# Plain layer re-pipelined, residual base written by accumulating transfers, image-row products interleaved

### What is the reference?

```python
# h: [32, 165, 192], 36 patches + class token + 128 text rows each; 5280 rows of 192
h = concat([patch_tokens(x), txt], axis=1)
h = h + linear_attention(layernorm(h))            # "h1" in the kernel
z = layernorm(h)                                  # input of the feed-forward block, h is its residual base
y = z + softmax_attention(ln(z)) @ out_w.T + b    # "x1"
y = y + gelu(y @ mlp_w1 + mlp_b1) @ mlp_w2 + mlp_b2   # plain layer, hidden 768
xm = ln(y)
logits = xm @ gate_w.T + gate_b                   # 4 experts, the best 2 with softmax weights
moe = sum over e of comb[..., e] * (gelu(xm @ exp_w1[e] + exp_b1[e]) @ exp_w2[e] + exp_b2[e])
return h + y + moe
```

### What was edited?

Four things change.

1. The residual base. `h1` is stored into `out` by the attention stage; `X2` and `HH` go, the sum is made in place in `X` (four buffers instead of three), and GpSimd adds `X` to `out` with an accumulating DMA per group.
2. The order of the plain layer. The transposes of the next group come right behind `up`; `down` 0 waits for block k of `GL` ahead of product k; the normed rows are transposed behind `down` 1; the gate products and prefix sums go to free columns of the banks of `down` instead of `up`'s. VectorE writes the normed rows ahead of blocks 4 and 5.
3. The routing of a group runs one group later, `R` has three buffers instead of two, and GpSimd's scatters are cut into parts of 2, 2 and 4. The first plan covers one group less.
4. In the attention stage the products for the image rows (64 output columns for each image) alternate between the two images.

```diff
-XBUF = 3
+XBUF = 4
+RBUF = 3
-EARLY_GROUPS = GROUPS - 4
+EARLY_GROUPS = GROUPS - 5
...
-    h1d = nc.dram_tensor("h1_scratch", [B, S, D], F32, kind="Internal").ap()
+    h1_out = out[0:ROWS, :].rearrange("(b s) d -> b s d", s=S)
...
# SyncE
-        for n in range(GROUPS - 2):
-            step(n)
+        for n in range(XBUF, GROUPS):
+            sp.wait_ge(z2_ready, n - XBUF + 1)
+            sp.wait_ge(base_stored[n % XBUF], 16 * (n // XBUF))
+            load_x(n)
...
# GpSimd
-        def acc(n):
-            pool.wait_ge(hh_in, n * 16 + 16)
-            nc.gpsimd.tensor_tensor(HH[:, :, :], X2[:, :, :], HH[:, :, :], ALU.add).then_inc(acc_init, 1)
+        def rows_to_out(n):
+            nc.gpsimd.dma_start(out[n * GT:n * GT + GT, :].rearrange("(a p) d -> p a d", p=TB), X[:, n % XBUF, :, :],
+                                accum_op=ALU.add).then_inc(base_stored[n % XBUF], 16)
...
-        def routed(n):
-            pool.wait_ge(var2_ready, n + 1)
-            nc.gpsimd.tensor_tensor(rs2[:, :], ve2[:, :], eps_half[0:TB, 0:TG], ALU.pow).then_inc(rstd2_ready, 1)
-            acc(n)
-            if n > 0:
-                scatter(n - 1, (n - 1) % 2)
-            lexp(n)
+        def step(n):
+            if n > 0:
+                rstd2(n - 1)
+                rows_to_out(n - 1)
+            if n > 2:
+                scatter(n - 3, range(4, 6))
+            if n > 1:
+                lexp(n - 2)
+            if n > 2:
+                scatter(n - 3, range(6, 8))
+            if n > 1:
+                scatter(n - 2, range(0, 4))
...
         add_tile(0)
-        scatter(GROUPS - 1, (GROUPS - 1) % 2)
-        for i in range(1, TILES):
+        scatter(GROUPS - 2)
+        lexp(GROUPS - 1)
+        add_tile(1)
+        scatter(GROUPS - 1)
+        for i in range(2, TILES):
             add_tile(i)
...
# ScalarE, step: gate_input(n - 1) moves behind token_high(n + 1)
...
# VectorE, step
-            mlp_hidden(n, range(2, KH))
+            mlp_hidden(n, (2, 3))
             if later:
                 x2_normed(n - 1)
-            else:
-                w1_low(NF - 1)
-            if n > 1:
-                weights(n - 2)
-                positions(n - 2)
-            if n - 2 == EARLY_GROUPS - 1:
-                plan_early()
-            if 1 <= n < NF:
-                w2_low(n)
-            if later:
-                routing(n - 1)
+            mlp_hidden(n, (4, 5))
             if n + 1 < GROUPS:
                 token_low(n + 1, (n + 1) % 2)
             else:
                 row_low(0)
                 row_meta(0, 0, 0)
-            if later:
-                prefix_read(n - 1)
+            if n == 0:
+                w1_low(NF - 1)
+            if 1 <= n < NF:
+                w2_low(n)
+            if n - 3 == EARLY_GROUPS - 1:
+                plan_early()
+            if n > 1:
+                routing(n - 2)
+                weights(n - 2)
+                prefix_read(n - 2)
+                positions(n - 2)
...
# TensorE, attention stage (lin_v and lin_m alike)
-            for b in range(2):
-                for k in range(2):
+            for k in range(2):
+                for b in range(2):
                     last = mm(PS[64 * b:64 * b + 64, 7, 0:D], XAT[0:KA[k], k, b, P:D], wva[0:KA[k], k, :], k == 0, k == 1)
...
# lin_tokens: the image products of both images move behind b == 1
+                for c in range(2):
+                    mm(image_out[c], MT[:, c, q], VL[:, c, :], True, False)
+                for c in range(2):
+                    own = slice(64 * c, 64 * c + NIMG)
+                    last = mm(image_out[c], MI[own, q], VL[own, 2, :], False, True)
...
# TensorE, plain layer
             for t in ts:
                 bank = PS[0:TB, 4 + t, :]
-                if t == 0:
-                    pe.wait_ge(hid_ready, s * KH + KH + 3)
                 pe.wait_ge(down_read, s * TG + t + 1)
                 for k in range(KH):
+                    if t == 0:
+                        pe.wait_ge(hid_ready, s * KH + k + 1 + 3)
                     mm(bank[:, 0:2 * D], gh[:, k, TB * t:TB * t + TB], w(k, 2 * D), k == 0, False)
...
-            down(n, GH[0], GL[0], mlp_w2, b2r[:, 0, :], (0,))
-            if later:
-                gated_T(n - 1, 1 - at)
-            down(n, GH[0], GL[0], mlp_w2, b2r[:, 0, :], (1,))
-            if later:
-                gate(n - 1, n)
             if n + 1 < GROUPS:
                 tokens_in(n + 1)
             else:
                 rows_T(0)
+            if n > 2:
+                pe.wait_ge(prefix_read_done, n - 2)
+            down(n, GH[0], GL[0], mlp_w2, b2r[:, 0, :], (0, 1))
+            if later:
+                gated_T(n - 1)
             down(n, GH[0], GL[0], mlp_w2, b2r[:, 0, :], (2,))
             if later:
-                prefix(n - 1, n)
+                gate(n - 1, n)
+            if n > 1:
+                prefix(n - 2, n)
             down(n, GH[0], GL[0], mlp_w2, b2r[:, 0, :], (3,))
```

More of the change, by code:

```diff
@@ L278, in build_program @@
     earlier_f = ZF[0:TB, 0, 0:TB]
-    HH = sb(two, "HH", [TB, TG, D])
-    X2 = sb(two, "X2", [TB, TG, D])
+    R0 = sb(two, "R0", [TB, TG, RC])
+    sb(two, "spare_two", [P, 2 * TG * D - TG * RC - 480])
     X = sb(two, "X", [TB, XBUF, TG, D])
@@ L284, in build_program @@
     GL0 = sb(two, "GL0", [P, KH, GT], F32R)
-    R = sb(two, "R", [TB, 2, TG, RC])
+    R1 = sb(two, "R1", [TB, TG, RC])
+    R2 = sb(two, "R2", [TB, TG, RC])
+    R = (R0, R1, R2)
     GH1 = sb(two, "GH1", [P, KH, GT], F32R)
@@ L359, in build_program @@
     x_in = [sem(f"x_in{b}") for b in range(XBUF)]
-    hh_in = sem("hh_in")
     actT_ps = sem("actT_ps")
@@ L372, in build_program @@
     dest_ready = sem("dest_ready")
-    scattered = [sem("scattered0"), sem("scattered1")]
+    scattered = [sem(f"scattered{b}") for b in range(RBUF)]
     up_ps = sem("up_ps")
@@ L382, in build_program @@
     z2_ready = sem("z2_ready")
-    acc_init = sem("acc_init")
-    base_stored = sem("base_stored")
+    base_stored = [sem(f"base_stored{b}") for b in range(XBUF)]
     plan_ready = sem("plan_ready")
@@ L410, in build_program, with prefix_bank @@
     HALF = (range(KH // 2), range(KH // 2, KH))
+    GATE_AT = 2 * D
+    PREFIX_AT = GATE_AT + TG * NE
+    def prefix_bank(n):
+        return 4 if n < GROUPS - 2 else 7
     def xbuf(i):
@@ L456, in h1_store @@
             sp.wait_ge(h1_ready, i + 1)
-            store_tile(i, H1, h1d, h1_stored)
+            store_tile(i, H1, h1_out, h1_stored)
             if more:
@@ L521, in rows @@
             return t[bass.ds(n * GT, GT), :].rearrange("(a p) d -> p a d", p=TB)
-        x1_rows, h1_rows = (t.rearrange("b s d -> (b s) d") for t in (x1d, h1d))
+        x1_rows = x1d.rearrange("b s d -> (b s) d")
         def load_x(n):
@@ L535, in _ @@
         x1_store(PAIRS - 1)
-        sp.wait_ge(h1_stored, PAIRS * 48 + 1)
         sp.wait_ge(x1_stored, PAIRS * 48 + 1)
[L541 to L554, removed]
         for f in range(1, NF):
@@ L572, in lists_ready @@
             sp.wait_ge(plan_ready, plans)
-            for w in range(2):
-                sp.wait_ge(scattered[w], 16 * TG * TOPK * ((groups + 1 - w) // 2))
+            for w in range(RBUF):
+                sp.wait_ge(scattered[w], 16 * TG * TOPK * ((groups + RBUF - 1 - w) // RBUF))
         sp.wait_ge(w1_stored, 16 * NE)
@@ L581, in _ @@
             load_w1(i, i)
-        for n in range(GROUPS - 2, GROUPS):
-            step(n)
         for i in range(2, TILES):
@@ L691, in lexp, with scatter, rstd2 @@
             nc.gpsimd.tensor_tensor(lex[:, :, :], euler[:, :, :], ldf[:, :, :], ALU.pow).then_inc(lexp_ready, 1)
[L693 to L699, removed]
-        def routed(n):
+        def scatter(n, parts=range(TG * TOPK)):
+            for part in parts:
+                t, k = part // TOPK, part % TOPK
+                if part == 0:
+                    pool.wait_ge(dest_ready, n + 1)
+                nc.gpsimd.indirect_dma_start(
+                    listd[:, :], bass.IndirectOffsetOnAxis(ap=dest[:, n % 2, t, k:k + 1], axis=0), R[n % RBUF][:, t, :], None,
+                    bounds_check=NE * REGION - 1, oob_is_err=False).then_inc(scattered[n % RBUF], 16)
+        def rstd2(n):
             pool.wait_ge(var2_ready, n + 1)
             nc.gpsimd.tensor_tensor(rs2[:, :], ve2[:, :], eps_half[0:TB, 0:TG], ALU.pow).then_inc(rstd2_ready, 1)
-            acc(n)
+        def step(n):
             if n > 0:
-                scatter(n - 1, (n - 1) % 2)
-            lexp(n)
+                rstd2(n - 1)
[8 more added lines that the diff above has]
+                scatter(n - 2, range(0, 4))
         pool.wait_ge(filled, FILLED)
+        pool.wait_ge(h1_stored, PAIRS * 48 + 1)
         for n in range(GROUPS):
-            routed(n)
+            step(n)
+        rstd2(GROUPS - 1)
+        rows_to_out(GROUPS - 1)
+        scatter(GROUPS - 3, range(4, 8))
+        lexp(GROUPS - 2)
         def add_tile(i):
@@ L716, in add_tile @@
                 if i == 0 and t == 0:
```

(123 more changed lines are left out.)

### What does the profiler show before the change?

The page is one execution under the profiler, slowest core; times in us unless marked ns, Lnnn a source line. Parts: engine busy times, 40 slices in busy tenths (PEclk is TensorE's granted clock), DMA queues, the critical chain, the costliest instruction groups (busy, mean ns, idle before and its releaser), DMA issues.

```text
span 1427.3 us, 28243 instructions
## 1 busy us (share of the span) xinstructions
PE 1273.9 (89%) x9938; PEld 1066.4 (75%) x9938; DVE 996.0 (70%) x2685; ACT 665.5 (47%) x1520; POOL 419.8 (29%) x395
## 2 busy tenths in 40 slices
PE   4599999999999999999986798988889999999996
PEld 3377776776767777677764687877888999989895
DVE  2367767677777777777765666657588788787874
ACT  0155455554555645555545644344344445344441
POOL 1111101111011111011100045656556445354544
PEclk7699999999999999999997998999899999999998
DMA  2091221011211122110300523232546666666653
GB/s 89 20 266 30 59 57 51 21 44 58 58 51 36 29 58 58 51 54 11 84 15 8 210 62 89 70 88 70 183 153 166 162 163 147 175 142 180 147 126 31
DMA packets 98678, 127.37 MB, mean 89 GB/s; under 512 B 8954, under 2 KB 90883, under 8 KB 94636
## 3 DMA queue, kind: packets, MB, share of 16 engines
q1 hardware_dynamic: 79980, 108.86, 25.4%
q0 software_dynamic: 18624, 17.56, 7.9%
HBM read 73.00 MB, written 53.38 MB: 89 GB/s over the span
## 4 chain that ended last, share of the span: by engine, by line
PE 66%; DVE 15%; issue 9%; ACT 5%; POOL 2%; DMA 1%; POOLq 0%; DVEq 0%; SPq 0%; ACTq 0%
PE PS L1480 57%; PE PS L1483 10%; ACT GF L914 3%; POOL rs L632 2%; DVE st L999 2%; DVE GL L1244 1%; DVE XA L1010 1%; DVE nb L1075 1%; DVE mv L1002 1%; DVE Z L1010 1%; DVE H L1042 1%; ACT XAT L733 1%; DVE H L1039 1%; ACT PX L755 1%; DVE PT L1080 1%
## 5 line engine op out<-in xcount | busy, mean ns | idle before, releaser
L1480 PE MATMUL PS<-w2r,GH 128*120 (+1 forms) x864 | 270.9, 373 | 31.9 <-DVE GL L1244 31.9
L914 ACT ACTIVATE GF<-PS,b1c 128x480 f32<-128x480 f32 x216 | 142.0, 658 | 232.0 <-PE PS L1480 230.3
L632 POOL TENSOR_TENSOR rs<-ve,minus_half 128x3 f32<-128x3 f32 (+1 forms) x80 | 58.8, 735 | 639.6 <-DVE ve L1004 639.6
L1480 PE MATMUL PS<-w2r,GL 128*120 (+1 forms) x864 | 222.9, 258 | 0.0
L720 POOL DMA_INDIRECT out<-YO,ids x100 | 170.8, 1708 | 169.5 <-DVE flag L1427 117.8
L755 ACT ACTIVATE PX<-PS,nb 128x165 f32<-128x165 f32 x576 | 176.9, 414 | 66.1 <-DVE nb L1075 57.7
L1480 PEld LDWEIGHTS PS<-w2r,GH 128*120 128x120 f32 x864 | 164.8, 191 | 36.9 <-DVE GL L1244 33.4
L1480 PE MATMUL PS<-XH,w1r 128*128 128x480 f32 x432 | 171.6, 397 | 9.4 <-DVE XS L1215 4.8
L1480 PEld LDWEIGHTS PS<-w2r,GL 128*120 128x120 f32 x864 | 167.2, 194 | 0.0
L1483 PE MATMUL PS<-ident,PX 128*128 128x128 f32 x864 | 138.0, 288 | 19.5 <-DVE PT L1080 11.5
L1075 DVE TENSOR_REDUCE nb<-PS 128x6 f32<-128x990 f32 x96 | 113.5, 1183 | 50.8 <-PE PS L1480 50.4
(11 more groups left out here) (249 smaller groups left out, 2387.1 us busy)
## 6 DMA issues: line engine op xcount, KB each, us to landing
w1r<-expert_w_parts SPq DMA_DIRECT2D x25, 1536.0 KB, 7.2
expert_rows<-empty SPq DMA_DIRECT2D x45, 369.4 KB, 5.8
RT<-expert_rows SPq DMA_DIRECT2D x25, 369.4 KB, 3.8
X<-x_scratch SPq DMA_DIRECT2D x11, 360.0 KB, 3.8
HH<-h_scratch SPq DMA_DIRECT2D x11, 360.0 KB, 3.8
out<-HH SPq DMA_DIRECT2D x11, 360.0 KB, 3.0
XP<-in_patches SPq DMA_DIRECT2D x32, 108.0 KB
H<-in_txt SPq DMA_DIRECT2D x16, 192.0 KB, 3.8
```

The lines of the kernel that those rows point to most:

```text
L632: nc.gpsimd.tensor_tensor(rs[:, k - 1, 0:n], ve[:, k - 1, 0:n], eps_half[:, 0:n], ALU.pow).then_inc(rstd_ready[k - 1], 1)
L914: nc.scalar.activation(GF[:, m % 3, :], PS[:, 2 + m % 2, 0:GT], ACT.Gelu, bias=bias, scale=1.0).then_inc(gelu_ready, 1)
L1480: return nc.tensor.matmul(o, l, r, start=start, stop=stop)
```

### What were the times without the change?

| | |
|---|---|
| median of 3 executions | 1432.71 us (1432.6 to 1438.87) |
| traced execution: its time, its span | 1429.07 us, 1427.3 us |
| mean granted TensorE clock | 0.954 |
| busy PE, DVE, ACT, POOL | 1273.9, 996.0, 665.5, 419.8 us |

### What did the forecast say?

The prediction took the plain layer's chain to run through TensorE, stalled once per group before `down`. 1432.7 - 45 (plain layer) - 13 (attention layer) gives 1375 us, 8 times in 10 between 1353 and 1400.

### Faster or slower?

Change in run time: -3.6%.

| | before | changed |
|---|---|---|
| median | 1432.65 us (1431.09 to 1438.87) | 1383.15 us (1379.34 to 1391.22) |
| ratio, with its 95% interval | | 0.964 (0.9603 to 0.9676) |
| traced span | 1427.3 us | 1381.5 us |
| mean granted clock | 0.954 | 0.961 |
| from the last row sum of the attention stage to the first of the plain layer | 25.9 us | 20.3 us |

A row sum is here VectorE's addition of finished products to the rows in `X`: one per pair of images in the attention stage, one per group in the plain layer, so their starts mark the pairs and the groups. The ratios are the recorded ones; they are not the quotients of the medians beside them (here 0.9654).

The account below looks back on a forecast made before the run.

Parts of the forecast that it names:

- that mechanism: Plain layer: `down` starting block by block shrinks TensorE's wait, 28.9 us in ten, to some tenths each and removes the low clock.
- the low clock came after each wait: Plain layer: after each wait for the last `GL` block the granted clock is 0.50, with transposes taking 1.60 us against 0.88.
- the low clock after it should go: Plain layer, behind the wait of `down`: the 0.50 clock disappears; wait and slow stretch together 6.0 of 23.9 us per group.
- the forecast's 4.8 us per group: Plain layer: gain taken for each of nine or ten groups, out of 6.0 us of wait and slow work.
- 45 us for the plain layer: Plain layer in total: 4.8 us saved in each of nine or ten groups.
- The attention stage: 13 us forecast: Attention layer: alternating image products between two images saves 13 us over 16 pairs, after VectorE waits give part back.
- said to fall from 1.9 to 1.0 us: Attention layer: eight image-product records of `lin_tokens` fall from about 1.9 to 1.0 us by alternating column groups.
- The two other sets by some tenths: Attention layer: the image products other than those of `lin_tokens` also get faster, by some tenths of a microsecond.
- waits on VectorE give part back: Attention layer: waits on VectorE return part of the 1.2 us per pair, leaving 13 us over 16 pairs.
- The forecast of 1.2 us per pair: Attention layer: the three sets of image products together save 1.2 us per pair of images, before waits on VectorE.
- The expert layer stays as it is: Expert layer: no change in time.
- The rival, GpSimd out of time at the shorter period: Plain layer: GpSimd's scatters, power and transfer no longer fit, normed rows come late, TensorE waits: 1440 us; slower given 0.03.

### Why was the prediction right, and where it missed?

The forecast was 1375 us, 58 us less; measured were 1383.15 us, 49.5 less, ratio 0.964 (0.9603 to 0.9676).

**The main cause is the wait for the last low part and the low clock behind it.** Before, `down` stood still for 2.95 us per group until all six blocks of `GL` were there, and then, in six of ten groups, TensorE worked for 5.8 us at 0.50 of the clock. With nothing but the wait cut into blocks, the kernel before went from 1440.6 to 1408.1 us (ratio 0.9797, 0.9757 to 0.9837), and its ten groups from 232.3 to 210.9 us: 11.1 us less of idle time, and 10.3 us less of busy time for the same products, as the clock was low for 10.2 us in all instead of 47.8. With the whole wait put back into the changed kernel it took 1412.3 us (ratio 0.9812, 0.9773 to 0.985), with ten groups in 228.0 us instead of 201.0: 16.4 us of idle time and 10.6 us of busy time more. Both say that the wait is worth 21 to 27 us in the plain layer. The forecast took that mechanism, and for the wait it was right: it fell from 28.9 us in ten to 2.4 us in eight.

That the low clock came after each wait was read too broadly. Of the ten waits before, of 2.7 to 3.0 us each, six were followed by 6.8 us at 0.50 (5.8 us of them work), two by 3.4 us and two by none. Behind the wait of 2.94 us that ended at 956.9 us:

```profile
956.90:963.00 6.10, 6.06 (x50) 6.06 (x51) 2.28 (x12) 1.39 (x2) 2.13 (x3) 1.00 0.48 129
```

What decides between them no run here shows. The forecast priced every group like the one it had read (23.9 us), while the mean was 23.2.

The Trainium skill, "TensorE: Matmul & The Clock Gate", section "What's actually happening", says that the clock follows how busy the array has been recently. The trace of before agrees for eight of its ten waits: in one, the clock fell to 0.50 during the gap of 2.94 us and stayed there for nearly 6 us of work.

**The step that failed: "the low clock after it should go".** It went from `down` and came back elsewhere. The change put the gate products right ahead of the prefix sums, 2.6 us of products with 4 to 16 columns, and behind seven of these nine pieces the clock was 0.50 for 3.4 us or more, 27.4 us in ten groups, with TensorE busy all the time; 3.4 us at half clock cost 1.7 us (with the block wait alone, groups without it took 20.61 us and two with it 22.25). So a group fell from 23.9 to 20.3 us and not to 19.1, as the forecast's 4.8 us per group had it. The sum of one group from the traces: 2.7 us less idle time (2.95 and 0.26) and 0.9 us less busy time (20.97 and 20.11), 3.6 us. Over ten groups the idle time fell by 25.7 us and the busy time by only 5.6. With the prefix sums set apart and the routing early enough for them, eight of ten groups took 19.0 to 19.2 us at a clock of 1.00, close to what the forecast had counted on. The median of that kernel was 1377.9 against 1383.9 us beside it, with overlapping intervals; the 8.2 us over ten groups are the traces'.

**45 us for the plain layer** were 36.9: 31.3 in ten groups and 5.6 in the first. The 8.1 us short are about what the separated prefix sums won in the trace (8.2 us).

**The attention stage: 13 us forecast, 12.5 found, but with other parts, so that the number is in part luck.** The products of `lin_tokens` were said to fall from 1.9 to 1.0 us; they fell from four pairs of records at about 0.47 us to two, 0.93 us less per pair of images, and a pair took 43.13 us from row sum to row sum instead of 44.04, 0.91 us less. "The two other sets by some tenths" was wrong: these 16 records took 2.28 and 2.01 us before, and 2.28 and 2.00 after. The rows show that nothing was to be had there. In the kernel before, groups by line and form, 380 to 700 us:

```profile
L1480 PE MATMUL PS<-VL,MT 128*64 128x192 f32 x28 | 7.5, 352 | 0.0
...
L1480 PE MATMUL PS<-consts,XAT 128*64 128x192 f32 x28 | 3.9, 352 | 0.0
```

The same 28 records of 352 ns covered 7.5 us in `lin_tokens` and only 3.9 us in `lin_v`: these already overlapped in twos. Why they did so in their old order stays open. Also, "waits on VectorE give part back" did not happen: 0.91 of the 0.93 us arrived. The forecast of 1.2 us per pair was too high by the tenths that were not there, its cut to 0.8 (13 us over 16 pairs) for the waits had no ground in a row, and the two missed in opposite directions. With the order of `lin_tokens` alone put back, a pair took 44.03 us again. The Trainium skill, "TensorE: Matmul & The Clock Gate", section "Packing small matmuls — row/col tiling", says that small matmuls with a tile position each can run concurrently in the same array; the four records in 0.55 us, where two took 0.54, agree.

**"The expert layer stays as it is"** missed 3.6 us. From the last row sum to the end the changed kernel took 391.2 us in both of its traces, the kernel before 387.6 and the kernel before with only the block wait 387.9; the changed kernel with the whole wait put back, and with the prefix sums apart (with and without the early routing), took 390.9 to 391.5, and with the old order of `lin_tokens` 393.2. PE's waits for GELU in that part are 4.8 us in four instead of 2.0 in two, in the first expert tiles, where VectorE now has the routing of two groups on its hands. No run put that routing back alone, so the cause is read from the traces and not shown.

**The rival, GpSimd out of time at the shorter period, did not come.** The chain of the changed kernel does run through GpSimd's scatters and its power for a stretch, which looks like it. But the waits tell otherwise, 780 to 1000 us:

```profile
POOL rs L696 <- DVE ve L1286: 53.1, 11, 22.9
```

The power waits for VectorE's moments, 1.9 us in the group at 914 us; GpSimd had done its scatters. And with the same work on GpSimd, groups of 19.0 us were possible.

What the rest of the re-pipelining is worth (transposes behind `up`, normed rows ahead of blocks 4 and 5, three `R` buffers, the base in `out`) is bounded, not split: 9.9 us in the ten groups if it comes to the block wait (210.9 and 201.0 us), 4.3 us if it comes without it (232.3 and 228.0 us), in both cases less the 3.6 us lost in the expert layer. The 5.6 us of the first group are 3.0 with the block wait alone. That the accumulating transfers by themselves save or cost anything was not tried.

### What carries over to other kernels?

Price a wait of TensorE with the clock behind it: here a wait of 2.95 us was followed, in six of ten groups, by work at half clock that cost 2.9 us more. Cutting the wait into pieces took away 11.1 of 29.4 us of idle time and 10.3 us of slow work with one line. Keep narrow products apart as well: 2.6 us of them in one piece were followed by a low clock of the busy engine seven times of nine, while with full products between them, and no wait for the routing, it stayed at 1.00. And before products are interleaved over column groups, look at whether the records already overlap: here 28 records of 352 ns had a busy time of 7.5 us where the change was worth something, and of 3.9 us where it was worth nothing.

### What did the runs show of the hardware that was not expected?

- The granted clock fell to 0.50 for 3.4 us (once 6.8) without any idle time of TensorE, behind 24 products of 4 to 16 columns in 2.6 us, in seven of nine groups. With full products between the two sets, and the routing early, it was 1.00 over all ten groups.
- The length of a low stretch varied: 3.4 us behind a wait of 2.0 us; 6.8, 3.4 or none behind waits of 2.94 to 2.97 us; and 13.6 us around a wait of 3.1 us that narrow products followed.
- 1.8 us of idle time within 4 us, in pieces of at most 1.3 us, left the clock at 1.00; with nearly the same pieces (1.9 us within 4) it fell for 3.4 us in another group.
